# One decoder layer with a routed expert stage: router logits taken from wider projections, routing weights and running sums on GpSimd, the last result rows over two queues

## The chip, the cores and the metric

The kernel runs on one core of a Trainium2 chip. The metric is device microseconds of one execution, lower is better. Three runs of the kernel before gave 629.35, 629.41 and 630.78 us; their median, 629.41 us, is the number that counts. TensorE is called PE, VectorE DVE, ScalarE ACT, GpSimd POOL and SyncE SP.

## The reference

x is 64 sequences of 64 tokens of 128 features, so 4096 tokens. Three blocks follow each other:

```
x = x + attention(layernorm(x))                     # SELF: 16 heads of 8, causal
x = x + ff(cross_attention(layernorm(x), ctx))      # CROSS: keys and values from ctx (96 wide)
z = layernorm(x)
h = z + rotary_attention(rmsnorm(z, g1)) @ wo       # ROTARY, causal
n = rmsnorm(h, g2)
logits = n @ w_router                               # 8 experts
topw, topi = top_k(softmax(logits), 2); topw /= sum(topw)
out = x + h + sum over the 2 experts: topw * (silu(n @ wg) * (n @ wu)) @ wd
```

## The kernel before

The tokens are cut into 8 tiles of 512 tokens (4 sub-tiles of 128 rows). A tile goes through three jobs, SELF, CROSS and ROTARY; the 24 jobs are interleaved in a fixed order, tile t's ROTARY job last. A job has 4 pairs (two sequences each), so the first stage, the attention stage, walks through 96 pairs. For each pair PE computes scores into one PSUM area (`ps_s`), DVE takes their row maxima (L1444) and subtracts them (L1448), PE transposes the result (L1231), ACT takes exponentials (L1278), PE multiplies with the values (L1247) and DVE divides by the sums (L1458, L1460). The scores of the next pair may only be written once L1448 of this pair is done. I call the time from one L1444 to the next the period of a pair.

The rest of a job's work is cut into named steps. The table `STEPS` puts each step into a pair of an earlier or later job and into place 0 or 1 of that pair, so that it stands between the pair's fixed work; every engine walks through the same list and does its own part of each step. The steps of a tile's ROTARY job that matter here, all after its attention, are

- `v`: the values' projection, whose result ACT copies into `vbd`; `wo`: the output projection, to which DVE adds the normalised rows, giving `hres`; `st2` and `ap2`: the RMS norm (statistics on DVE, factors on POOL, rows on ACT);
- `hT`: PE transposes the normed rows, ACT copies them out; `lg`: PE multiplies them with the router's weights, ACT copies the logits out;
- `c0`, `c1`, `c2`: DVE finds the two largest logits, then which experts these are, then adds up how many rows each expert has so far (`sel`, `carried`);
- `w1`: one power on POOL, for the two experts' weights; `rk`: PE turns the running sums into ranks; `pl`: DVE turns ranks into row numbers and finishes the weights;
- `m0` to `m7`: POOL scatters the tile's rows into DRAM by expert with 8 indirect DMAs (L1676).

The second stage is 71 blocks of 128 rows of one expert each. In block j PE transposes the rows of block j + 3 (L824), does gate and up of block j + 2 (L834, 12 matmuls) and down of block j (L842, 6 matmuls); the rows were loaded by SP from where the moves put them, and POOL scatters the results of a block with one indirect DMA (L798, called y). The last tiles' steps, of which the attention stage has no room left for, stand between the blocks by the table `TAIL_AT`; there POOL's order, all in one queue, mixes scatters, moves, `w1`, `st2` and `ap2`. Blocks 0 to 32 (`FULL` is 33) need only rows of tiles 0 to 4; before SP may load block 33, every move of all tiles must have landed. Tiles 5, 6 and 7 are `LAST-2`, `LAST-1` and `LAST` in that table.

At the end SP loads the expert results of the last three tiles from DRAM, DVE adds them to the residual, and SP stores.

## Time and profile before

| what | us |
|---|---|
| median of three runs | 629.41 |
| the profiled execution | 625.43 |
| its span, from first to last instruction | 623.6 |
| PE busy in it | 558.8 |
| DVE busy | 468.2 |
| ACT busy | 386.4 |
| POOL busy | 259.8 |

The attention stage runs to about 442 us, the blocks from there to about 607 us, and the end takes the rest. Busy shares are averages over these stages. What an engine's work costs is read from the pairs or blocks in which another engine waits for it.

### The profile page before, as it was taken

The numbers are of one execution on the slowest core, as the hardware profiler recorded it, in microseconds if no ns is written. First come the engines' busy times: TensorE is split into PE (matmuls) and PEld (weight loads), VectorE is DVE, ScalarE is ACT, GpSimd is POOL, SyncE is SP. The second block draws the span as 40 slices with busy tenths as digits, with TensorE's granted clock in tenths as the row PEclk, the third lists the DMA queues.
The fourth block names the chain that finished last, engine by engine and source line by source line (L and its number), as shares of the span: only waits on it lengthen the run. The fifth ranks groups of instructions, "written<-read, shape, count | busy, mean of one in ns | idle before, by whom it ended". The sixth has DMA issues, their size and how long they took to land.

```text
span 623.6 us, 28754 instructions
## 1 busy us (share of the span) xinstructions
PE 558.8 (90%) x11801; PEld 449.6 (72%) x11801; DVE 468.2 (75%) x1147; ACT 386.4 (62%) x805; POOL 259.8 (42%) x365
## 2 busy tenths in 40 slices
PE   4899999899999988999999899887799999999990
PEld 2677767667666766676667666665699999999980
DVE  5888888788878799888998989899565673433552
ACT  2766667566656675658676555643666666676650
POOL 5111111111211144445365564737257777744551
PEclk9999999999999999999999999998999999999996
DMA  6323222201000101010010010110132123432445
GB/s 160 98 87 100 72 73 70 84 19 34 21 7 29 37 4 33 29 49 31 6 59 26 28 38 15 38 33 29 50 82 80 57 87 87 112 95 79 131 141 172
DMA packets 45215, 38.64 MB, mean 62 GB/s; under 512 B 11504, under 2 KB 37808, under 8 KB 45088
## 3 DMA queue, kind: packets, MB, share of 16 engines
q1 hardware_dynamic: 36688, 23.96, 13.4%
q0 software_dynamic: 4320, 8.92, 4.4%
q10 hardware_dynamic: 4080, 3.93, 2.1%
q8 instruction: 96, 1.57, 1.0%
q14 instruction: 31, 0.25, 0.1%
HBM read 18.75 MB, written 12.01 MB: 49 GB/s over the span
## 4 chain that ended last, share of the span: by engine, by line
PE 60%; DVE 22%; issue 6%; POOL 5%; ACT 3%; DMA 3%; SPq 0%; POOLq 0%; DVEq 0%; ACTq 0%
PE ps_s L834 13%; PE ring L1231 8%; PE ring L1185 7%; DVE rmax L1444 7%; PE ring L842 6%; DVE shifted L1448 6%; PE ps_s L1219 5%; PE ring L1247 5%; PE ring L1072 3%; PE ps_s L1200 2%; PE ring L1164 2%; PE ring L1078 2%; DVE stats L1468 2%; POOL moved_dram L1676 2%; PE ring L1160 2%
## 5 line engine op out<-in xcount | busy, mean ns | idle before, releaser
L1278 ACT ACTIVATE probsT<-ring 128x512 f32<-128x512 f32 x192 | 104.5, 594 | 112.8 <-PE ring L1231 111.9
L1444 DVE TENSOR_REDUCE rmax<-ps_s 128x16 f32<-128x1024 f32 x96 | 117.1, 1220 | 15.8 <-PE ps_s L1219 14.6
L1448 DVE TENSOR_TENSOR shifted<-ps_s,rmax 128x1024 f32<-128x1024 f32 x96 | 117.6, 1225 | 10.2 <-PE ring L1072 0.5
L1231 PEld LDWEIGHTS ring<-const,shifted 128*128 128x128 f32 x768 | 83.7, 142 | 42.4 <-issue 40.6
L1231 PE MATMUL ring<-const,shifted 128*128 128x128 f32 x768 | 106.9, 282 | 4.5 <-DVE room L1563 2.1
L931 DVE TENSOR_TENSOR room<-room,ps_s 128x384 f32<-128x384 f32 x71 | 39.3, 554 | 75.6 <-PE ring L842 57.0
L1247 PEld LDWEIGHTS ring<-vbd,probsT 128*32 128x32 f32 x6144 | 63.1, 110 | 42.3 <-issue 25.6
L798 POOL DMA_INDIRECT y_dram<-room x71 | 70.2, 988 | 53.0 <-DVE room L936 40.2
L834 PE MATMUL ps_s<-room 128*128 128x128 f32 x648 | 81.5, 276 | 1.4 <-issue 0.7
L1247 PE MATMUL ring<-vbd,probsT 128*32 128x18 f32 x6144 | 72.3, 187 | 8.4 <-issue 5.9
L834 PEld LDWEIGHTS ps_s<-room 128*128 128x128 f32 x648 | 76.7, 192 | 2.2 <-issue 1.4
L1676 POOL DMA_INDIRECT moved_dram<-moved,pos_i x56 | 55.7, 994 | 46.9 <-PE ps_s L1219 24.4
L1609 POOL TENSOR_TENSOR pt<-mv,small 128x4 f32<-128x4 f32 x24 | 4.8, 200 | 164.4 <-DVE mv L1473 164.4
L1219 PE MATMUL ps_s<-room,qT 32*64 32x256 f32 x1536 | 63.8, 394 | 2.8 <-DVE shifted L1448 2.1
L842 PE MATMUL ring<-w_exp,room 128*128 x426 | 59.1, 275 | 0.5 <-DVE room L936 0.5
L875 ACT ACTIVATE room<-w_exp 128x768 f32 x54 | 45.4, 843 | 19.5 <-issue 19.0
L842 PEld LDWEIGHTS ring<-w_exp,room 128*128 128x128 f32 x426 | 53.2, 192 | 0.7 <-issue 0.7
L1349 ACT ACTIVATE vbd<-ring 64x256 f32<-64x256 f32 x96 | 38.2, 398 | 13.0 <-PE ring L1078 12.1
L1458 DVE RECIPROCAL rden<-ring 128x16 f32<-128x16 f32 x96 | 23.8, 248 | 16.3 <-PE ring L1247 15.7
L896 ACT ACTIVATE room<-ps_s 128x384 f32<-128x384 f32 x71 | 33.7, 474 | 2.9 <-PE ps_s L834 2.9
L1609 POOL TENSOR_TENSOR rstd<-pt,small 128x4 f32<-128x4 f32 x32 | 33.1, 1035 | 2.5
L1200 PE MATMUL ps_s<-maskb,identb 32*64 32x256 bf16 (+1 forms) x1024 | 24.1, 256 | 8.1 <-DVE shifted L1448 6.7
(199 smaller groups left out, 912.9 us busy)
## 6 DMA issues: line engine op xcount, KB each, us to landing
room<-kS SPq DMA_DIRECT2D x92, 64.0 KB
room<-moved_dram SPq DMA_DIRECT2D x71, 65.0 KB, 1.9
room<-y_dram ACTq DMA_DIRECT2D x10, 256.0 KB, 3.1
room<-in_x SPq DMA_DIRECT2D x8, 256.0 KB, 4.2
cin<-in_ctx SPq DMA_DIRECT2D x8, 192.0 KB, 2.8
w_exp<-in_L_ffn_wg SPq DMA_DIRECT2D x8, 192.0 KB, 3.0
w_exp<-in_L_ffn_wu SPq DMA_DIRECT2D x8, 192.0 KB, 3.1
w_exp<-in_L_ffn_wd SPq DMA_DIRECT2D x8, 192.0 KB, 3.5
```

The lines of the kernel that those rows point to most:

```text
L798: G.indirect_dma_start(out=y_dram, in_=yb[r], in_offset=None, out_offset=bass.IndirectOffsetOnAxis(ap=xb[r].bitcast(I32)[:, E:E + 1], axis ...
L834: last = mm(bank[r][:, k * P:(k + 1) * P], w, xbT[r], start=True, stop=True)
L842: last = mm(y_bank[r], hh[r][:, k * P:(k + 1) * P], weights(e, W_DOWN + k * E, E), start=(k == 0), stop=(k == HC - 1))
L875: nc.scalar.activation(w_held[c % HELD], w, ACT.Copy).then_inc(w_copied, 1)
L1185: last = mm(ps_g[:, some], w, (cT if kind == CROSS and name == "k" else xT)[:, some], start=True, stop=True)
L1219: last = mm(ps_s[SEQ * b:SEQ * b + SEQ, g], qT[r][some, tok:tok + SEQ], kbd[r][some, :, tok:tok + SEQ], start=not causal, stop=True)
L1231: last = nc.tensor.transpose(ring[u.bank][:, k * P:(k + 1) * P], flat[:, c:c + P], ident)
L1247: last = mm(ring[u.bank][rows, c:c + 2 * (D + 1)], probsT[p % 2][:, k, rows], vbd[r][:, at:at + 2 * (D + 1)], start=True, stop=True)
L1278: nc.scalar.activation(probsT[p % 2][:, 4 * g:4 * g + 4, :], ring[u.bank][:].rearrange("p (k c) -> p k c", c=P), ACT.Exp, scale=SCALE)\
L1444: V.reduce_max(rmax[p % 2][:].rearrange("p (g k) -> p g k", g=GROUPS), ps_s, AX.X).then_inc(rmax_ready, 1)
L1448: V.tensor_tensor(shifted[p % 2][:].rearrange("p (g k) s -> p g k s", g=GROUPS), ps_s, rmax[p % 2][:].rearrange("p (g k) -> p g k", g=GROU ...
L1676: G.indirect_dma_start(out=moved_dram, in_=moved[b][:, k, s, :], in_offset=None, out_offset=bass.IndirectOffsetOnAxis(ap=pos_i[b][:, k, s: ...
```

## The change

Three parts come together. First, the router's logits no longer come from the normed rows: the router's matrix, with g2 folded in and multiplied by `wo` for the attention's part, is put beside the value projection (`w_values`, 136 columns instead of 128) and beside the output projection (`w_out`). 136 columns for four sub-tiles do not fit one PSUM bank, so `v` and `wo` each split into two steps, three sub-tiles and one (`vx`, `wox`). ACT copies the 8 extra columns of `v` into `of_rows`, POOL scales them back (`undo`), DVE adds them to the extra columns of `wo` (`unscaled`), POOL multiplies with the RMS factor (`logits`). The steps `hT` and `lg` are gone. Second, the weights of the two experts, the row numbers written beside them and the running sums go from DVE to POOL: `w1` is now six POOL instructions instead of one, `c2` six instead of none, and `c1` and `pl` lose work on DVE. Third, at the end SP loads the first expert's rows of the last three tiles and ACT the second's, and the last tile is added and stored in two halves, one by each queue. The two moments at which the tables put `c2` and `w1` are as before.

```diff
-         ROTARY: (((), ()), (("oT",), ("wo", "st2")), ((), ("ap2",)), ((), ("hT",)))},
+         ROTARY: (((), ()), (("oT",), ("wo", "wox", "st2")), ((), ("ap2",)), ((), ()))},
...
-         ROTARY: (((), ("lg",)), (("c0",), ("c1", "c2")), (("w1",), ("rk",)), (("pl",), ()))},
+         ROTARY: (((), ()), (("c0",), ("c1", "c2")), (("w1",), ("rk",)), (("pl",), ()))},
...
-    3: (("st2", LAST), ("hT", LAST - 1)),
+    2: (("wox", LAST), ("c2", LAST - 2), ("w1", LAST - 2)),
+    3: (("st2", LAST),),
     4: (("rk", LAST - 2),),
-    5: (("lg", LAST - 1), ("ap2", LAST)),
+    5: (("ap2", LAST),),
     6: (("pl", LAST - 2),),
-    7: (("c0", LAST - 1), ("hT", LAST)),
+    7: (("c0", LAST - 1),),
...
-    10: (("lg", LAST),),
...
     def choose_dve(dve, n):
...
-        V.tensor_tensor(gap[:], top[:, :, 1], top[:, :, 0], ALU.subtract).then_inc(gap_ready, 1)
...
-    def carry_dve(dve, n):
...
     def place_dve(dve, n):
...
-        V.tensor_copy(pos_i[r][:], pos_f[:])
...
-        V.tensor_copy(moved[r][:].bitcast(I32)[:, :, :, E], rows)
-        dve.wait_ge(weight_ready, t + 1)
-        in_turn(dve, V.tensor_scalar(wsum[:], w1st[:], 1.0, None, ALU.add))
-        in_turn(dve, V.reciprocal(moved[r][:, 0, :, E + 1], wsum[:]))
-        V.tensor_tensor(moved[r][:, 1, :, E + 1], w1st[:], moved[r][:, 0, :, E + 1], ALU.mult).then_inc(rows_known, 1)
+        V.tensor_copy(pos_i[r][:], pos_f[:]).then_inc(rows_known, 1)
...
+    def load_late(eng, k):
...
+        for t in range(TILES_A, TILES):
+            eng.dma_start(y_at(t)[k], late_rows(k, t)).then_inc(second_loaded[t - TILES_A] if k else y_loaded[t], 16)
...
+        def wide_out(name, n):
...
+            V.tensor_tensor(hres[:, subs, :], rows[:, :, 0:P], fres[t % 4][:, subs, :], ALU.add)
+            V.tensor_tensor(unscaled[t % 2][:, subs, :], rows[:, :, P:], of_rows[t % 4][:, subs, :], ALU.add)\
+             .then_inc(ring_drained[u.bank], 1)
...
             elif name == "w1":
-                G.tensor_tensor(w1st[:], base_e, gap[:], ALU.pow).then_inc(weight_ready, 1)
+                pool.wait_ge(top_ready, t + 1)
+                step(gap[:], top[:, :, 1], top[:, :, 0], ALU.subtract)
+                step(w1st[:], base_e, gap[:], ALU.pow)
+                step(wsum[:], w1st[:], one, ALU.add)
+                step(moved[b][:, 0, :, E + 1], wsum[:], minus_one, ALU.pow)
...
+                G.tensor_copy(moved[b][:].bitcast(I32)[:, :, :, E], rows)
+                step(moved[b][:, 1, :, E + 1], w1st[:], moved[b][:, 0, :, E + 1], ALU.mult, weight_ready)
+            elif name == "c2":
+                pool.wait_ge(hot_ready, t + 1)
+                step(carried[:, 0, :], region_at[:] if t == 0 else carried[:, SUB, :], no_rank[:], ALU.add)
+                step(sel[:], chosen[:, 0], chosen[:, 1], ALU.add)
+                for s in range(SUB):
+                    step(carried[:, s + 1, :], carried[:, s, :], sel[:, s, :], ALU.add,
+                         sel_ready if s == SUB - 1 else None)
...
             elif name in MOVES:
...
+                pool.wait_ge(weight_ready, t + 1)
```

On POOL, the stretch of the second stage from the third result scatter (block 2) on, before (a row is one instruction or several alike, out<-in by the program's names, and the shape):

```order
L798 DMA y_dram<-room 10112x128 x3
L1669 TENSOR_TENSOR w1st<-small,gap 128x4
L798 DMA y_dram<-room 10112x128
L1609 TENSOR_TENSOR pt<-mv 128x4
L1609 TENSOR_TENSOR pt<-pt,mv 128x4
```

The same place now:

```order
L820 DMA y_dram<-room 10112x128 x3
L1674 TENSOR_TENSOR carried<-carried,no_rank 128x8
L1674 TENSOR_TENSOR sel<-chosen 128x32
L1674 TENSOR_TENSOR carried<-carried,sel 128x8 x4
L1674 TENSOR_TENSOR gap<-top 128x4
L1674 TENSOR_TENSOR w1st<-small,gap 128x4
L1674 TENSOR_TENSOR wsum<-w1st,small 128x4
L1674 TENSOR_TENSOR moved<-wsum,small 128x4
L1750 CAST moved<-const 128x8
L1674 TENSOR_TENSOR moved<-w1st,moved 128x4
L820 DMA y_dram<-room 10112x128
L1674 TENSOR_TENSOR pt<-mv 128x4
```

Twelve instructions stand between the third and the fourth scatter where one stood; the same twelve stand ahead of the moves of tile 6 and of tile 7 where one stood.

On DVE, the end of `c1` and then `c2` of the first tile in the attention stage, up to the next pair's division, before:

```order
L586 TENSOR_REDUCE first_at<-keyed 128x4
L587 TENSOR_TENSOR chosen<-const,first_at 128x32
L592 COPY carried<-region_at 128x8
L593 TENSOR_TENSOR sel<-chosen 128x32
L595 TENSOR_TENSOR carried<-carried,sel 128x8 x4
L1563 TENSOR_TENSOR room<-ring,room 128x512
L1458 RECIPROCAL rden<-ring 128x16
```

And now:

```order
L598 TENSOR_REDUCE first_at<-keyed 128x4
L599 TENSOR_TENSOR chosen<-const,first_at 128x32
L1627 TENSOR_TENSOR room<-ring,room 128x512
L1509 RECIPROCAL rden<-ring 128x16
L1511 TENSOR_TENSOR att<-ring,rden 128x128
```

The six instructions of `c2` have left DVE, so that the next step follows `c1` at once.

## Rows read from the trace of the kernel before

**Rows 1.** The page: each engine's busy time, share of the span, instructions

```profile
PE 558.8 (90%) x11801; PEld 449.6 (72%) x11801; DVE 468.2 (75%) x1147; ACT 386.4 (62%) x805; POOL 259.8 (42%) x365
```

**Rows 2.** Windows: stretch, length, busy PE, PEld, DVE, ACT, POOL, PEclk, DMA

```profile
287.75:291.29 3.54, 3.52 (x114) 2.85 (x114) 2.99 (x4) 2.88 (x5) 2.51 (x3) 1.00 0.29 99
306.56:311.30 4.74, 4.74 (x95) 2.61 (x94) 4.60 (x8) 3.44 (x7) 1.97 (x2) 1.00 0.05 14
311.30:316.09 4.79, 4.79 (x105) 3.63 (x104) 4.55 (x15) 2.50 (x5) 2.81 (x5) 1.00 0.24 80
316.09:321.00 4.91, 4.30 (x104) 3.33 (x103) 4.63 (x14) 3.70 (x10) 2.67 (x6) 1.00 0.18 51
367.32:373.55 6.23, 6.23 (x128) 4.44 (x126) 5.68 (x22) 3.03 (x6) 3.55 (x4) 1.00 0.16 55
373.55:378.60 5.05, 4.56 (x115) 3.04 (x114) 4.60 (x17) 4.29 (x11) 3.61 (x9) 1.00 0.01 3
378.60:383.50 4.90, 4.39 (x122) 3.89 (x123) 4.51 (x14) 2.02 (x5) 1.70 (x2) 1.00 0.08 27
402.64:408.09 5.45, 5.45 (x116) 3.32 (x116) 4.91 (x8) 3.25 (x8) 4.93 (x6) 1.00 0.13 41
```

**Rows 3.** Timeline of DVE: start, length, what; one tile's gap, then its c2

```profile
411.85 1.06 DVE L572 TENSOR_TENSOR gap<-top 128x4 f32<-128x4 f32 x1
...
417.55 0.17 DVE L592 COPY carried<-carried 128x8 f32<-128x8 f32 x1
...
417.85 0.77 DVE L595 TENSOR_TENSOR carried<-carried,sel 128x8 f32<-128x8 f32 x4
```

**Rows 4.** Groups by line: busy, mean ns, idle before and who ended it

```profile
L1460 DVE TENSOR_TENSOR att<-ring,rden 128x128 f32<-128x128 f32 x96 | 28.0, 291 | 3.3
...
L1565 DVE TENSOR_TENSOR hres<-ring,fres 128x512 f32<-128x512 f32 x8 | 5.5, 681 | 0.0
...
L572 DVE TENSOR_TENSOR gap<-top 128x4 f32<-128x4 f32 x8 | 2.2, 278 | 0.3
```

**Rows 5.** Timeline of POOL from the third result scatter on

```profile
459.20 0.96 POOL L798 DMA_INDIRECT y_dram<-room  x1 [1.48 <-DVE room L936]
460.19 1.05 POOL L1669 TENSOR_TENSOR w1st<-small,gap 128x4 f32<-128x4 f32 x1
461.44 1.03 POOL L798 DMA_INDIRECT y_dram<-room  x1 [0.20 <-issue]
462.50 0.21 POOL L1609 TENSOR_TENSOR pt<-mv 128x4 f32<-128x4 f32 x1
462.79 0.20 POOL L1609 TENSOR_TENSOR pt<-pt,mv 128x4 f32<-128x4 f32 x1
...
465.19 1.03 POOL L798 DMA_INDIRECT y_dram<-room  x1 [0.80 <-POOL rstd L1609]
...
468.72 0.63 POOL L1665 COPY moved<-moved 128x512 f32<-128x512 f32 x1
470.74 1.00 POOL L1676 DMA_INDIRECT moved_dram<-moved,pos_i  x1 [1.40 <-DVE moved L616]
```

**Rows 6.** Chain that ended last, in order of time, near block 33

```profile
515.91 2.78 DMA moved_dram<-moved,pos_i
...
519.48 1.91 DMA room<-moved_dram
```

**Rows 7.** Timeline of PE: two waits, and the rows' transposes of block 33

```profile
122.34 0.64 PE L1072 MATMUL ring<-const,cin 128*96 128x128 f32 x4 [2.46 <-DMA cin<-in_ctx]
...
521.43 0.33 PE L824 MATMUL ring<-const,room 128*128 128x128 f32 x1 [1.34 <-DMA room<-moved_dram]
```

**Rows 8.** Windows, as in rows 2: just after the first wait of rows 7

```profile
123.07:126.48 3.41, 3.41 (x88) 2.62 (x81) 1.83 (x4) 0.90 (x2) 0.16 (x1) 0.50 0.02 5
```

**Rows 9.** Timeline of the end: SP's issues and DVE's additions

```profile
611.31 2.71 SPq L746 DMA_DIRECT2D room<-y_dram  x6
...
618.09 0.69 DVE L735 TENSOR_TENSOR room<-room 128x512 f32<-128x512 f32 x1 [1.68 <-DMA room<-y_dram]
```

More of the change, by code:

```diff
@@ L426, in _build @@
     warm = sb("warm", [P, 1])
-    logits = sb("logits", [P, SUB, EXPERTS])
+    logits = [sb(f"logits{r}", [P, SUB, EXPERTS]) for r in range(2)]
+    of_rows = [sb(f"of_rows{r}", [P, SUB, EXPERTS]) for r in range(4)]
+    unscaled = [sb(f"unscaled{r}", [P, SUB, EXPERTS]) for r in range(2)]
+    undo = [sb(f"undo{r}", [P, SUB]) for r in range(2)]
     top = sb("top", [P, SUB, EXPERTS])
@@ L539, in _build @@
     y_loaded = [sem(f"y_loaded{t}") for t in range(PARTS)]
+    second_loaded = [sem(f"second_loaded{t}") for t in range(TILES_A, TILES)]
     first_added = sem("first_added")
@@ L955, in combine_dve @@
         for t in range(TILES_A, TILES):
-            for k in range(2):
-                add_y(dve, t, k)
+            add_late(dve, t)
     block = ctx.enter_context(nc.Block())
@@ L1079, in values, with wide @@
             return last
+        def wide(ps_g, src, w, rest):
+            for k, s in enumerate(range(SUB - 1, SUB) if rest else range(SUB - 1)):
+                last = mm(ps_g[:, k * WIDE:(k + 1) * WIDE], src[:, s * P:(s + 1) * P], w[:], start=True, stop=True)
+            return last
         def drained(u):
@@ L1165, in use @@
                                   start=(k == 0), stop=(k == 1))
-            elif name == "lg":
-                for s in range(SUB):
-                    last = mm(ps_g[:, s * EXPERTS:(s + 1) * EXPERTS], hT[:, s * P:(s + 1) * P], w_r[:],
-                              start=True, stop=True)
             elif name == "rk":
@@ L1240, in attend @@
                 drained(used("v", n))
+            elif p == SUB - 1 and KIND_OF[n] == ROTARY:
+                drained(used("vx", n))
             free(u)
@@ L1339, in first_out, with wide_values_out @@
             last.then_inc(ring_drained[u.bank], 1)
+        def wide_values_out(u, n):
+            rest = u is used("vx", n)
+            subs = slice(SUB - 1, SUB) if rest else slice(0, SUB - 1)
+            act.wait_ge(ring_filled, u.filled())
+            rows = ring[u.bank][:, 0:(subs.stop - subs.start) * WIDE].rearrange("p (s c) -> p s c", c=WIDE)
+            nc.scalar.activation(of_rows[TILE_OF[n] % 4][:, subs, :], rows[:, :, P:], ACT.Copy)
+            v = vbd[n % 2][:].rearrange("p (s b k c) -> p b s k c", s=SUB, b=2, c=2 * (D + 1))
+            ps = rows[:, :, 0:P].rearrange("p s (k q d) -> p q s k d", q=2, d=D)
+            for b in range(2):
+                for q in range(2):
+                    last = nc.scalar.activation(v[SEQ * q:SEQ * q + SEQ, b, subs, :, q * (D + 1):q * (D + 1) + D],
+                                                ps[SEQ * b:SEQ * b + SEQ, q], ACT.Copy)
+            last.then_inc(ring_drained[u.bank], 1)
         def values_out(u, n):
@@ L1550, in use @@
                     dve.wait_ge(b2_added, t + 1)
-                elif name == "wo" and kind == ROTARY:
-                    wait(dve, base_ready, t)
-                    dve.wait_ge(third_rows, t + 1)
                 elif name in ("q", "qr"):
@@ L1595, in _ @@
         G = nc.gpsimd
-        eps5, eps6, neg_half, zero, base_e = [small[:, SUB * k:SUB * k + SUB] for k in range(5)]
+        eps5, eps6, neg_half, zero, base_e, one, minus_one = [small[:, SUB * k:SUB * k + SUB] for k in range(7)]
+        G.memset(one, 1.0)
+        G.memset(minus_one, -1.0)
+        G.memset(no_rank[:], 0.0)
         G.memset(eps5, 1e-5)
```

188 lines of the change are left out of this document (119 added, 69 removed).

## The prediction

> **What bounds the kernel now.** The page comes first: PE is busy for 90% of the span, DVE for 75%, POOL for 42% [rows 1]. These are averages over two stages with different limits, so I split them.
>
> In the attention stage I read periods, from one row maximum to the next, and set pairs that differ by one step beside each other [rows 2]. The lower limit is 3.54: at 287.75 tile 1's `hT` sits in a pair of 3.54 and costs nothing. Most later pairs are longer, and both PE and DVE are then nearly full: 6.23 with PE 6.23 and DVE 5.68 at 367.32. There the routing steps count. In the block stage PE is full, so everything between blocks costs its own length, except where the rows of block 33 are late.
>
> The second reading is POOL's timeline [rows 5]. From the first move of tile 5 at 470.74 the scatters and moves stand back to back: up to the last move of tile 7 at 515.91 there are 35 DMAs and two powers in 45.2 us, which at 1.25 for a power [rows 5] is 1.26 from one DMA to the next, with 0.96 to 1.03 of it busy. The move at 470.74 still waited 1.40, mostly for DVE's `pl`; behind it this queue has no such wait. The third is the chain [rows 6]: this last move lands 2.78 later, SP loads block 33's rows, 1.91, and PE, which had already stood still for 1.34, begins the transposes of block 33 at 521.43 [rows 7]. So POOL is idle for more than half of the span and yet, from 470 to 521, it sets when block 33 starts. An instruction added to POOL ahead of 515.91 moves all that follows.
>
> **The change, part by part.**
>
> *Attention stage: what leaves PE and DVE.* Six tiles (0 to 5) have their routing there.
> - `lg` and the gap of `c0`. The pair at 367.32 has both `lg` and `c0`; the pair at 311.30 is alike without them: 6.23 against 4.79. `c0` stays on DVE without its gap (mean 278 ns [rows 4]), so DVE's 5.68 less about 0.2 is the new limit, 5.5: 0.7 gained. Less where DVE is closer already; I take 0.5 to 0.7 for five tiles and 0.1 for the sixth: 3.0.
> - `c2`. It takes DVE from 417.55 to 418.62, 1.07 [rows 3]. In the pair at 373.55 (5.05) PE's 4.56 lies 0.5 below, so `c2` is worth 0.5 to 1.05 there, and I take 0.65; in two of the five pairs DVE alone sets the period, there 1.05: 4.0 together.
> - `pl` loses four of its seven instructions; four alike take 0.77 [rows 3]. Its pair at 378.60 has DVE 4.51 and PE 4.39 of 4.90, so 0.2 to 0.8 per tile: 2.4 for five.
> - `hT`. The pair with it at 402.64 (5.45) against 306.56 (4.74) without: 0.7; at 287.75 nothing. Over six tiles: 1.8.
>
> Sum of the gains 11.2.
>
> *What comes in.* The addition of `wo` on DVE becomes 384 and 128 columns with a small one behind each. 128x512 takes 681 ns, 128x128 291 [rows 4], so a fixed part of about 0.16; two more of it, cut by overlap, with the small ones: 0.35 (estimate). The pair with this step at 316.09 is DVE's (4.63 of 4.91), so it shows fully: six times, 2.1. The six is the count of tiles 0 to 5. Tile 6's stands just before the blocks and delays their start by another 0.35. ACT loses two copies of `hT` and `lg` and gets four more and two of logits: some 0.3 per tile, with 3.70 of 4.91 busy already at 316.09; I take 0.1 per tile, 0.6. The wider columns on PE (136 for 128, 8 matmuls) are worth under 0.1 per tile, counted as nothing. Attention stage: 11.2 − 2.1 − 0.6 = **−8.5**, then **+0.35**. Bounds: −4.5, if half of the gains fall away to the other engine of the pair, and −12.5, if every us that leaves DVE (about 2.1 per tile) shows and the split is hidden.
>
> *Block stage: what POOL gets.* No row shows these instructions on POOL; the nearest are its own small ones: 0.20 busy, 0.29 from one to the next [rows 5], and a power, 1.05, with 0.20 until what follows. `c2` is six steps: 1.75. `w1` is four of 0.29 (the cast of eight numbers counted as one) and two powers of 1.25, less the one power of before: 1.16 + 2.5 − 1.25 = 2.4. Together 4.1 per tile. What is late next:
> - Tile 5's, in block 2. POOL then reaches the end of `ap2`'s copy not at 469.35 (468.72 + 0.63) but, with 4.1 and 0.3 for the `logits` step, at 473.7, and the first move starts at about 474.0 for 470.74: the 1.40 of waiting is used up, and 3.3 are left.
> - Tile 6's and tile 7's stand in the stretch without any wait: 4.1 each.
>
> The last move is later by 3.3 + 4.1 + 4.1 = **11.5**. Bounds: 8.1, with 0.20 for each step and nothing between; 14, with as much as 0.80 behind a chain of steps, as ahead of the scatter at 465.19. I stay at the middle, since the steps are as the existing ones, one after the other on one semaphore.
>
> PE meanwhile saves `hT` and `lg` of tiles 6 and 7 between the blocks and stands still more: for ACT, whose `ap2` waits behind POOL's factors of tile 7 (4 later), and for `rk`, which waits for `sel` from POOL. All this lies in the wait for block 33, which is 1.34 now and would grow to about 7; neither gains nor costs there count.
>
> *The clock.* After PE's wait of 2.46 at 122.34 [rows 7] the granted clock is 0.50, so the lower level, for 3.41 us [rows 8]. With 7 us of standing still ahead of block 33 I expect this again, and in the blocks PE is the limit: half of 3.41, **+1.7**; bounds 0 and 2.5.
>
> *The end.* SP issues six loads in 2.71; DVE waits until 618.09 for tile 6's and adds two tiles in a row, four times 0.69 [rows 9], so the last store leaves at about 620.9 and the span ends at 623.6. With two queues the issue takes half, each tile's two loads come together, the last addition is halved, and the two stores go at once: I expect 0.8 from an earlier last landing with less addition behind it and 0.3 from the halves: **−1.1**; bounds −0.4 and −1.5. A page is against this. The Trainium skill (DMA: Bandwidth & Descriptors, "Issuing engines are not separate DMA queues") says that transfers issued by several engines run on the same 16 engines and that only issue time is saved. By that rule the loads' landing would stay and the end would gain 0.4, the sum 0.7 more. The trace cannot tell them apart, as all six come from one queue there.
>
> **Sum.** −8.5 + 0.35 + 11.5 + 1.7 − 1.1 = +3.95. Against the profiled execution: 625.43 + 3.95 = 629.4 (span 627.6). The median of the runs lies 4.0 above that execution, so I add the difference to it: 629.41 + 3.95 = 633.4.
>
> **Rivals.** 0.3%, 1.9 us, is about what a measurement of this kernel can tell from no change.
> - *POOL has room, and it gets faster.* If the twelve steps lay in POOL's gaps, the rows of block 33 would be no later and PE would keep what it saves between the blocks too, four steps like the four transposes at 122.34, 0.64 [rows 7], so 2.5: −8.5 + 0.35 − 2.5 − 1.1 = −11.75, 617.7. Against it: the queue has 1.40 of waiting in its last 45 us. It decides from a lateness of 7.5 down (−8.5 + 0.35 + 1.7 − 1.1); for 0.3% it would have to be 5.6 or less, or the attention stage give 10.5 and more with a lateness near 8. Chance 0.17.
> - *No measurable change.* Gains near 11 and lateness near 11, or no fall of the clock: 629.4 + 0 to 1. Speaks for it: three of my terms are close to cancelling. Chance 0.23.
> - *The pairs give little back.* PE and DVE both near full means that one takes the other's place, and ACT's longer copies come on top: −4.5 in place of −8.5, 637.4. Chance 0.15.
> - *POOL and DVE block each other.* The gap's subtraction once took 1.06 [rows 3], where the other seven, by the mean of 278, took 0.17 [rows 4]. If POOL's new instructions met DVE's remaining routing steps like that once or twice in each of five tiles, 0.9 each, 4.5 to 9 more: about 638 to 642. Against it: one in eight, and POOL's powers come after `c0` and `c1`, when DVE is at its maxima and subtractions. Chance 0.05.
>
> The Trainium skill (SBUF — State Buffer, "Who interferes with whom") has the rule behind the last: a DVE instruction with two SBUF inputs and a GpSimd instruction that reads SBUF share a port, and the second waits until the first is done. The one long gap agrees with it.
>
> The forecast itself has the remaining 0.40. Faster 0.17, same 0.23, slower 0.60. The range takes in the no-change case and most of the two slower rivals, and cuts off the fastest: 626 to 639.
>
> **What would show it.** In the profile after: the period of pairs with `c0`, `c1`, `pl` shorter by 0.2 to 1, the attention stage ending at about 434; the last move of tile 7 at about 519 (515.91 − 8.1 + 11.5), and PE waiting some 7 us ahead of block 33's transposes, which start at about 525; a granted clock of 0.50 behind it; the last store leaving 1 us earlier after the last scatter. I am wrong if PE does not wait there: then POOL's steps were shorter than its small ones are now, or the blocks are bound elsewhere.

## The result and the profile after

The changed kernel takes 646.99 us (median of 641.45, 644.53, 649.45 and 650.14), the kernel before, run beside it, 629.38: the ratio is 1.027, 95% interval 1.019 to 1.036. It is 17.6 us slower, where 4.0 slower was forecast (633.4), and lies outside the range. The profiled execution of after (644.53) has a span of 642.6 against 623.6, so 19.0 to explain. Cut at the same four places of both traces (starts of DVE's row maximum of a pair, of POOL's last move and of its last scatter), with the prediction's terms beside them:

| stretch | before | after | difference | predicted |
|---|---|---|---|---|
| start to the 50th row maximum (start-up and the first 12 jobs) | 217.56 | 218.44 | +0.9 | |
| from there to the last row maximum | 222.15 | 226.40 | +4.2 | −8.15, both together |
| from there to the last move of tile 7 | 76.20 | 89.86 | +13.7 | +11.5 |
| from there to the last scatter | 93.02 | 95.24 | +2.2 | +1.7 |
| from there to the end of the span | 14.65 | 12.61 | −2.0 | −1.1 |

The last three went as forecast, each a little further. The attention stage went the other way: 5.1 longer, where 8.15 less was forecast, and this is most of the miss. Not all of the 5.1 need be the change's doing: the kernel with only the end changed, whose attention stage is the one of before, takes 224.53 and 224.68 for the second stretch in its two profiles, 2.4 and 2.5 more than before. Their difference from before lies almost wholly ahead of the 58th row maximum; the 38 pairs behind it take 184.35 before, 184.50 and 184.59 there, and 186.24 in the changed kernel. So 1.9 of the 5.1 stand clear of such differences.

The page's line for the engines answers to [rows 1]. DVE has 7.6 us less to do, POOL 31.3 more, and PE's busy time is nearly the same. So the longer span is time in which PE stands still, 82.0 us (642.6 − 560.6) for 64.8; where it does, the line does not tell.

```profile
PE 560.6 (87%) x11708; PEld 449.8 (70%) x11708; DVE 460.6 (72%) x1084; ACT 387.3 (60%) x839; POOL 291.1 (45%) x488
```

The windows of single pairs (columns as in [rows 2]) answer to the pairs there and to their neighbours: with `c1` and without the sums on DVE (300.35, 378.88), the pair behind, which has `rk` and `pl` (304.44, 382.98), with the split `wo` (319.76), with `c0` and without `lg` (373.01). The last but one has the split `v` and a wait of its own; the last is a stretch of the lower clock around block 33's start.

```profile
300.35:304.44 4.09, 4.09 (x110) 2.40 (x108) 3.78 (x11) 2.98 (x7) 2.93 (x11) 1.00 0.02 4
304.44:310.08 5.64, 4.62 (x110) 3.85 (x108) 4.12 (x10) 2.65 (x6) 3.67 (x11) 1.00 0.00 0
319.76:325.22 5.46, 3.85 (x102) 3.07 (x100) 4.98 (x18) 4.38 (x15) 2.68 (x6) 1.00 0.08 23
373.01:378.88 5.87, 5.66 (x120) 3.72 (x120) 5.53 (x22) 3.03 (x6) 4.24 (x5) 1.00 0.20 70
378.88:382.98 4.10, 3.87 (x111) 2.73 (x112) 3.79 (x11) 3.30 (x12) 2.74 (x10) 1.00 0.02 4
382.98:390.11 7.13, 5.01 (x128) 4.24 (x127) 4.22 (x10) 3.71 (x9) 5.17 (x14) 1.00 0.04 12
244.08:250.74 6.66, 3.86 (x93) 2.87 (x94) 4.54 (x12) 4.62 (x15) 2.58 (x10) 0.82 0.00 0
538.47:545.30 6.83, 5.50 (x26) 5.50 (x27) 0.82 (x2) 2.18 (x5) 5.28 (x6) 0.50 0.40 110
```

The pair that lost the sums is 1.0 shorter (4.10 for 5.05 in [rows 2]), as DVE's 1.07 in [rows 3] promised. The pair behind it is 2.2 longer (7.13 for 4.90), and there neither PE (5.01) nor DVE (4.22) is full. What PE waits for is in its view of waits in the attention stage (290 to 395: us in total, times, longest):

```profile
PE ring L1202 <- POOLq L1679: 5.5, 3, 2.4
PE ring L1279 <- DVE unscaled L1580: 1.6, 1, 1.6
```

L1202 is the rank matmul `rk`, L1679 the end of POOL's running sums; the second line is an attend that waits once for the split addition of `wo`. POOL's timeline around the longest of the three shows why they end late. The two `undo` steps are the end of the next tile's layer norm, eleven steps long, done at 341.0; behind them in the queue stands a move, and only then, at 342.68, the sums, though DVE had `chosen` ready at 341.2. So the move holds them up, not the layer norm. PE starts the rank matmul at 344.45:

```profile
340.52 0.20 POOL L1674 TENSOR_TENSOR undo<-rboth,pt 128x4 f32<-128x4 f32 x1 [0.18 <-POOL shift L1674]
340.80 0.20 POOL L1674 TENSOR_TENSOR undo<-undo,rstd 128x4 f32<-128x4 f32 x1
341.61 1.04 POOL L1769 DMA_INDIRECT moved_dram<-moved,pos_i  x1 [0.61 <-DVE chosen L599]
342.68 0.21 POOL L1674 TENSOR_TENSOR carried<-carried,no_rank 128x8 f32<-128x8 f32 x1
342.98 0.25 POOL L1674 TENSOR_TENSOR sel<-chosen 128x32 f32<-128x32 f32 x1
343.31 1.04 POOL L1674 TENSOR_TENSOR carried<-carried,sel 128x8 f32<-128x8 f32 x4
```

PE's timeline has this wait and, among others, four more: one in the pair at 244.08, two in the block stage, and the start of block 33 that answers to [rows 7].

```profile
248.49 1.06 PE L1279 MATMUL ring<-vbd,probsT 128*32 128x18 f32 x64 [2.57 <-DVE room L1627]
...
344.45 0.41 PE L1202 MATMUL ring<-sel,const 128*128 128x32 f32 x2 [2.38 <-POOLq L1679]
...
476.06 0.30 PE L846 MATMUL ring<-const,room 128*128 128x128 f32 x1 [3.62 <-ACT room L912]
...
506.31 0.64 PE L1202 MATMUL ring<-sel,const 128*128 128x32 f32 x2 [4.10 <-POOLq L1679]
...
539.80 0.48 PE L846 MATMUL ring<-const,room 128*128 128x128 f32 x1 [4.28 <-DMA room<-moved_dram]
```

In the block stage POOL's timeline answers to [rows 5]: from the third result scatter to the first move of tile 5.

```profile
464.45 0.96 POOL L820 DMA_INDIRECT y_dram<-room  x1 [1.43 <-DVE room L960]
465.43 0.21 POOL L1674 TENSOR_TENSOR carried<-carried,no_rank 128x8 f32<-128x8 f32 x1
...
467.62 0.20 POOL L1674 TENSOR_TENSOR gap<-top 128x4 f32<-128x4 f32 x1 [0.53 <-POOL carried L1674]
...
470.42 0.20 POOL L1674 TENSOR_TENSOR moved<-w1st,moved 128x4 f32<-128x4 f32 x1
471.42 1.06 POOL L820 DMA_INDIRECT y_dram<-room  x1 [0.80 <-DVE room L960]
...
480.20 1.00 POOL L1769 DMA_INDIRECT moved_dram<-moved,pos_i  x1 [0.31 <-DVE pos_i L611]
```

Sums and weights take 465.43 to 470.62, 5.19 in all, and the scatter behind them starts 0.80 later. The move at 480.20 waits 0.31 for what had cost 1.40: the room is used up, as forecast. The chain of waits then runs as in [rows 6], only later: the last move at 534.70, its landing, SP's load, PE at 539.80, and behind it blocks at half pace.

```profile
534.70 2.33 DMA moved_dram<-moved,pos_i
...
537.82 1.94 DMA room<-moved_dram
...
539.80 0.48 PE ring L846
540.28 2.56 PE ps_s L856 x12
```

The end answers to [rows 9]:

```profile
632.33 1.28 SPq L751 DMA_DIRECT2D room<-y_dram  x3
632.36 1.32 ACTq L751 DMA_DIRECT2D room<-y_dram  x3
635.77 0.69 DVE L758 TENSOR_TENSOR room<-room 128x512 f32<-128x512 f32 x1 [7.25 <-DMA room<-y_dram]
...
637.17 0.69 DVE L758 TENSOR_TENSOR room<-room 128x512 f32<-128x512 f32 x1
...
639.41 0.76 DVE L763 TENSOR_TENSOR room<-room 128x256 f32<-128x256 f32 x2
639.87 0.37 SPq L770 DMA_DIRECT2D out<-room  x1
640.21 0.40 ACTq L770 DMA_DIRECT2D out<-room  x1
```

Issuing the six loads takes 1.3 in place of 2.71, and from the first issue to the span's end it is 10.2 (642.55 − 632.33) in place of 12.3. Tile 6's first addition, at 637.17, stands 4.84 behind the first issue, in place of 6.78 (618.09 − 611.31 in [rows 9]).

### The profile page after: what moved, and what is told of

Read it like the earlier page. It is cut to its first block, busy times and chain, and to the rows that moved or that the text cites. A ratio compares the mean times of both kernels' runs of the same rounds, so it can differ in the third digit from the quotient of the medians.

```text
span 642.6 us, 28789 instructions
## 1 busy us (share of the span) xinstructions
PE 560.6 (87%) x11708; PEld 449.8 (70%) x11708; DVE 460.6 (72%) x1084; ACT 387.3 (60%) x839; POOL 291.1 (45%) x488
## 3 DMA queue, kind: packets, MB, share of 16 engines
q1 hardware_dynamic: 36000, 23.04, 12.6%
## 4 chain that ended last, share of the span: by engine, by line
PE 57%; DVE 16%; POOL 10%; issue 8%; ACT 5%; DMA 3%; POOLq 0%; DVEq 0%; SPq 0%; ACTq 0%
PE ps_s L856 14%; PE ring L1261 8%; PE ring L1215 7%; PE ring L864 6%; PE ring L1279 6%; PE ps_s L1249 5%; DVE rmax L1495 5%; DVE shifted L1499 4%; POOL moved_dram L1769 2%; PE ps_s L1230 2%; PE ring L1095 2%; PE ring L1198 2%; POOL rstd L1674 2%; DVE stats L1519 1%; ACT xh L1331 1%
## 5 line engine op out<-in xcount | busy, mean ns | idle before, releaser
L1261 PE MATMUL ring<-const,shifted 128*128 128x128 f32 x768 | 108.2, 285 | 2.2 <-issue 2.1
L1279 PE MATMUL ring<-vbd,probsT 128*32 128x18 f32 x6144 | 73.6, 188 | 17.7 <-issue 7.0
L856 PE MATMUL ps_s<-room 128*128 128x128 f32 x648 | 85.9, 285 | 1.5 <-issue 0.6
L856 PEld LDWEIGHTS ps_s<-room 128*128 128x128 f32 x648 | 80.8, 201 | 2.2 <-issue 1.6
L1249 PE MATMUL ps_s<-room,qT 32*64 32x256 f32 x1536 | 65.1, 396 | 2.4 <-DVE shifted L1499 1.6
L864 PE MATMUL ring<-w_exp,room 128*128 x426 | 60.7, 281 | 0.5 <-DVE room L960 0.5
L864 PEld LDWEIGHTS ring<-w_exp,room 128*128 128x128 f32 x426 | 55.0, 197 | 0.7 <-issue 0.7
L912 ACT ACTIVATE room<-ring 128x128 f32<-128x128 f32 x71 | 19.6, 276 | 24.2 <-PE ring L846 21.6
L1215 PE MATMUL ring<-xT,w_f 128*128 128x512 f32 x64 | 30.9, 605 | 0.7 <-ACT xT L1452 0.7
```

The costliest lines, as they stand in the source:

```text
L856: last = mm(bank[r][:, k * P:(k + 1) * P], w, xbT[r], start=True, stop=True)
L864: last = mm(y_bank[r], hh[r][:, k * P:(k + 1) * P], weights(e, W_DOWN + k * E, E), start=(k == 0), stop=(k == HC - 1))
L1215: last = mm(ps_g[:, some], w, (cT if kind == CROSS and name == "k" else xT)[:, some], start=True, stop=True)
L1249: last = mm(ps_s[SEQ * b:SEQ * b + SEQ, g], qT[r][some, tok:tok + SEQ], kbd[r][some, :, tok:tok + SEQ], start=not causal, stop=True)
L1261: last = nc.tensor.transpose(ring[u.bank][:, k * P:(k + 1) * P], flat[:, c:c + P], ident)
L1279: last = mm(ring[u.bank][rows, c:c + 2 * (D + 1)], probsT[p % 2][:, k, rows], vbd[r][:, at:at + 2 * (D + 1)], start=True, stop=True)
```

## The experiments

Two theories were put against each other first. Theory Q: POOL's queue, served in order, brings the sums to PE too late, and this is what the attention stage lost. Theory W: the wider projections cost it. Differences of pairs and stretches below are between profiled executions, ratios are of the timed runs against the kernel before on the same chip.

**Sums back on DVE** (after, with `c2` on DVE as before):

```diff
+            elif name == "c2":
+                carry_dve(dve, n)
...
-            elif name == "c2":
...
-                step(sel[:], chosen[:, 0], chosen[:, 1], ALU.add)
-                for s in range(SUB):
-                    step(carried[:, s + 1, :], carried[:, s, :], sel[:, s, :], ALU.add,
```

> The changed kernel with the running sums (six additions per tile) given back to DVE; wide logits, weights on POOL and the end stay. Theory Q (POOL's queue serves the sums too late, and PE's rank matmul waits for them): the three long pairs of the changed kernel (5.64, 7.00, 7.13 us) go back to about 4.7 (5.5 less together), the four pairs that had lost about 1 us each get it back (4 more), the last move of tile 7 comes 5 us earlier, and part of the clock's fall goes: about 638 us. Theory W (the wide projections with the split addition on DVE cost what the attention stage lost; POOL is only late in the block stage): the attention stage stays as long or gets 4 longer, the block stage gives back 5: 645 to 647 us.

643.22 us, ratio 1.021 (1.015 to 1.027). The time lies between the two theories. The waits for the sums go, and two of the long pairs with them (5.64 to 4.34, 7.00 to 4.27); the pairs that had gained lose it again (4.09 to 5.07), and from the last row maximum to the last move it is 84.09 in place of 89.86: so far as theory Q has it. The third long pair does not go back: it takes 7.39 for 7.13, as PE waits 1.54 there for ACT's `h1T`, and the clock falls. And the attention stage did not get shorter: its last row maximum starts at 446.78, later than after's 444.84. So Q is half of the story at most. Two pairs stand out; here they are, the first with a wait of PE of 3.54, the second behind it, with the clock at 0.54 of full speed:

```profile
242.58:249.60 7.02, 3.25 (x93) 2.41 (x94) 5.37 (x17) 4.63 (x15) 2.14 (x6) 0.95 0.00 0
249.60:256.25 6.65, 6.65 (x112) 4.54 (x113) 3.61 (x8) 2.08 (x4) 2.45 (x5) 0.54 0.04 12
```

**Sums and weights back on DVE** (wide logits and the end remain):

```diff
-                step(w1st[:], base_e, gap[:], ALU.pow)
-                step(wsum[:], w1st[:], one, ALU.add)
-                step(moved[b][:, 0, :, E + 1], wsum[:], minus_one, ALU.pow)
...
+                G.tensor_tensor(w1st[:], base_e, gap[:], ALU.pow).then_inc(weight_ready, 1)
```

> The changed kernel with running sums and weights both on DVE as before; what is left of the change is the wide logits and the end over two queues. Theory Q: the attention stage ends within about 1 us of the kernel before, block 33's rows come within 2 us of it, the end gives 1 to 2 us: 627 to 630 us. Theory W: the attention stage is still about 5 us longer than before, the end gives 1 to 2: 632 to 636 us.

636.76 us, ratio 1.012 (1.005 to 1.018), 1.008 by the medians. The median is just above theory W's range, but the four executions go from 628.08 to 642.31, and the lowest is the profiled one; by its trace the last row maximum comes 2.8 later than before (442.49), between the theories. So this run does not decide between them. The last row maximum to the last move is 76.55, as before (76.20), so the 13.7 are split into 5.8 for the sums (89.86 − 84.09), 7.5 for the weights (84.09 − 76.55) and 0.35. This holds to about 2 us: the kernel with the end alone has 76.11 and 78.17 for the same stretch in its two profiles. In the attention stage what the wide logits do can now be read alone. The five pairs that lost `lg` are 0.1 to 0.3 shorter; five pairs with the split `wo` are 0.2 to 0.35 longer; the pair with the first wait (6.83 for 5.64) and the one at 415.60 (7.98 for 7.04) are longer, with PE busy for 3.06 and 3.95 of them; the 38 pairs together take 186.83, 2.3 more than with the end alone:

```profile
241.18:248.01 6.83, 3.06 (x94) 2.45 (x95) 5.37 (x17) 4.62 (x15) 2.04 (x5) 1.00 0.00 0
248.01:252.12 4.11, 4.11 (x115) 2.94 (x115) 3.83 (x11) 1.86 (x4) 0.85 (x1) 1.00 0.01 4
...
415.60:423.58 7.98, 3.95 (x108) 2.95 (x108) 6.82 (x28) 2.47 (x11) 0.69 (x4) 0.71 0.02 4
```

**The end alone** on the kernel before:

```diff
-        for t in range(TILES_A, TILES):
-            load_y(sp, t)
+        load_late(sp, 0)
...
+        load_late(act, 1)
+        store_half(act, 1)
```

> The kernel before with the end's loads and stores over two queues and the halved last addition, and nothing else. By the changed kernel's rows (12.61 us from the start of the last scatter's issue to the end of the span, for 14.65) 2.0 us less: 627.4 us. By the prediction's term 1.1 less: 628.3. If only the issue time is saved, 0.4 less: 629.0.

628.39 us, ratio 0.995 (0.991 to 0.999). Last scatter to end: 12.72 for 14.65, so 1.9 gained. From the first load's issue it is 10.3, as in the changed kernel. All profiles with the new end have 12.6 to 13.0 there; the other one with the old end, the next kernel's, has 14.15, so the gain is 1.2 to 2.1.

This kernel also shows how far two executions of one attention stage lie apart. The first row is a pair of the kernel before, the second the same pair here. The program is the same in both, and a wait of PE for DVE stands ahead, of 2.10 and of 2.09 us:

```profile
247.72:251.82 4.10, 4.10 (x116) 2.93 (x115) 3.83 (x12) 1.86 (x4) 1.38 (x2) 1.00 0.02 5
...
247.69:253.46 5.77, 5.77 (x111) 3.45 (x110) 4.00 (x13) 1.91 (x4) 1.38 (x2) 0.56 0.05 14
```

The granted clock was 0.50 for 6.83 us from 248.43 on. In the second profile of this kernel the pair takes 6.01, at 0.54.

**Sums and weights on POOL alone** (the kernel before, with the logits and the end as they were):

```diff
-            elif name == "c2":
-                carry_dve(dve, n)
...
+            elif name == "c2":
...
+                    step(carried[:, s + 1, :], carried[:, s, :], sel[:, s, :], ALU.add,
+                         sel_ready if s == SUB - 1 else None)
```

> The kernel before with the running sums and weights on POOL and nothing else: logits by their own transposes and matmuls, the end over one queue. Theory Q: long waits of PE for the sums in some attention pairs and block 33 some 13 us late with a fall of the clock: 642 to 648 us. Theory W: the attention stage gains about 7 to 8 us from DVE's lighter pairs, the block stage loses 11.5 and 1.7: about 635 us.

642.76 us, ratio 1.018 (1.012 to 1.023): theory Q's number. The pair with the sums is 4.15, the pairs behind it 5.57, 6.27 and 6.61 for 4.70, 4.70 and 4.90, and the last move comes 89.68 after the last row maximum. So POOL's part alone costs 11 us (642.76 − 631.69, the kernel before on that chip). By the times the wide logits come on top of this; in the attention stage the traces do not show a sum: the 38 pairs take 186.92 here, 186.83 with the wide logits alone and 186.24 with both.

What makes PE wait in the wide kernels was open. The row of PE there, in the kernel with sums and weights back on DVE, is

```profile
246.56 0.73 PE L1299 MATMUL ring<-vbd,probsT 128*32 128x18 f32 x64 [3.55 <-DVE room L1649]
```

and names DVE's addition of a `wo` that this attend does not use. But PE's results go through a ring of four banks, in the order of the steps. The wide `v` and `wo` each take two banks, `hT` and `lg` take none any more; by the program's list of users this attend (job 13, pair 1) takes the bank behind `wo` of job 12 now, before it was the bank behind the transposes of its own pair. DVE drains that `wo` only behind `c1` and `c2`. PE waited for the same addition before too, but one step later, in the transposes behind this attend, and for 2.10.

**Another bank**: the kernel with wide logits and the end alone, where two attends skip banks.

```diff
+    skipped = [0]
...
-        bank = len(uses) % BANKS if bank is None else bank
+        skipped[0] += {("att", 13, 1): 1, ("att", 22, 1): 2}.get(key, 0)
+        bank = (len(uses) + skipped[0]) % BANKS if bank is None else bank
```

> The kernel with wide logits and the end alone (sums and weights on DVE), where the attends of two pairs (job 13, pair 1 and job 22, pair 1) skip one or two banks of PE's ring of four, so that they take the bank of a v and not that of the wo before it; nothing else differs. Theory R (the two extra ring users of the wide projections bring an attend onto the bank of wo, which DVE drains only behind its routing steps): PE's waits of 3.52 and 3.81 us there fall to 1 to 2, the pairs of 6.83 and 7.98 come back to about 5.6 and 7.0, the attention stage is 2 us shorter, and no fall of the clock follows the first. Theory C (ACT's longer copies of v make PE wait there): both waits stay within 0.3 us.

629.76 us, ratio 1.000 (0.997 to 1.003), for 1.012 with the same instructions on the other banks. That the bank made PE wait there, as theory R has it, is shown: the wait of 3.55 is cut into 0.97 and 1.28, now for ACT, the pair is 5.64 again, and the one of 7.98 is 7.36, where 7.0 was expected.

```profile
248.36 0.73 PE L1302 MATMUL ring<-vbd,probsT 128*32 128x18 f32 x64 [0.97 <-ACT vbd L1407]
...
251.57 0.66 PE L1284 MATMUL ring<-const,shifted 128*128 128x128 f32 x4 [1.28 <-ACT cT L1477]
```

What the two waits cost the kernel is not shown. The two pairs are 1.8 shorter, but the attention stage is not 2 us shorter, as theory R has it: from the 50th row maximum to the last it takes 225.70 here and 225.38 there. In this profile the clock fell for 3.41 at 232.66, ahead of the first place, and for 13.65 at 427.21. By the medians the two kernels, run on two chips, lie 7.0 apart. The profiled execution with the 3.55 had no fall of the clock behind that wait and a span of 626.1 at a mean granted clock of 0.976, below this kernel's profiled 630.3 at 0.969; its other three took 634.2, 635.3 and 640.3 at 0.960 to 0.968. All ten with the other bank lie between 626.1 and 630.9. No trace of those three is on record, so whether falls of the clock behind the wait made them long stays open.

**Moves behind the sums** of the same pair (after, attention stage):

```diff
-    if place == 1:
-        yield from MOVES_AT.get((n, p), ())
     if n == N_JOBS - 1:
...
+    if place == 1:
+        yield from MOVES_AT.get((n, p), ())
```

> The changed kernel with the moves of a pair behind the other steps of that pair on POOL (so behind the sums) in the attention stage; the block stage is as it was. Theory Q (a move that waits for its pair and takes 1.0 us stands ahead of the sums on POOL): PE's waits for the rank matmul, 1.02, 2.38 and 2.12 us, fall by about 1.4 each, to 0 to 1; the pairs of 5.64, 7.00 and 7.13 come to 4.7 to 5.8; together 3 to 4 us less, about 643 us. If it is the layer norm's powers ahead of the sums and not the move, the waits shrink by 0.3 at most: 646 to 647 us.

648.15 us, ratio 1.027 (1.021 to 1.033), and the waits were 1.02, 2.46 and 2.12: unchanged. The edit did not do what it was for, as the timeline shows: with a move in every pair, it is now the move of the pair before that stands ahead of the sums (at 339.74, the sums behind it at 340.81). In this profile the clock fell behind both long waits, and the two pairs that took 7.00 and 7.13 in after take 10.02 and 10.07:

```profile
339.79:349.81 10.02, 7.55 (x108) 6.67 (x107) 4.27 (x10) 2.66 (x6) 7.06 (x15) 0.66 0.05 15
```

**End over two queues, sums of tiles 0 to 4 on POOL** (the kernel before, with the moves of a pair behind its other steps as in the experiment ahead):

```diff
+ON_POOL = 5
...
+        if t < ON_POOL:
+            return
...
+            elif name == "c2" and t < ON_POOL:
```

> The kernel before with the end over two queues, and the running sums of tiles 0 to 4 alone on POOL, with the moves of a pair behind them; tiles 5 to 7 keep them on DVE, so the block stage is as before; logits and weights as before. Theory Q: the pairs with the sums are 1 us shorter each (as in the two kernels that had all sums on POOL: 4.1 for 5.06), PE does not wait for them, since no move stands ahead: 4 us less than the kernel with the end alone, 1% under the kernel before, 623 to 625 us. If the sums come late for the rank matmul in spite of it, the pairs that follow give the gain back: 628 us.

629.23 us, ratio 0.999 (0.997 to 1.002): the second branch. The same move stood ahead of the sums, the pairs are 4.15 and then 5.57 and 6.84, and the 38 pairs take 188.35, 3.8 more than with the end alone, with two falls of the clock among them.

**No move ahead of the sums** (after):

```diff
+MOVE_SLOTS[1] = MOVE_SLOTS[2] = (0, 1, 2, 3, 4, 5, 7, 7)
```

> The changed kernel with the seventh move of tiles 1 and 2 put one pair later, so that no move stands on POOL ahead of the sums in the two pairs where PE waited longest for them (2.38 and 2.12 us; at the third place, 1.02, none stood there); nothing else differs. Putting the moves behind the other steps of their pair had left these waits, since the move of the pair before then stood there. Theory Q (POOL's order decides: the move with its start-up costs 1.1 to 1.7 ahead of the sums): both waits fall to about 1.0, the pairs of 7.00 and 7.13 to about 5.7, 2.6 us less in all, 644 us. If the sums' own length on POOL decides and the move does not matter: waits stay over 2, 647 us.

The trace says yes. In POOL's timeline the sums stand directly behind the layer norm and start 0.24 after DVE's `chosen`:

```profile
346.84 0.20 POOL L1675 TENSOR_TENSOR undo<-undo,rstd 128x4 f32<-128x4 f32 x1
347.28 0.20 POOL L1675 TENSOR_TENSOR carried<-carried,no_rank 128x8 f32<-128x8 f32 x1 [0.24 <-DVE chosen L600]
```

PE's timeline has the rank matmul behind it:

```profile
349.04 0.41 PE L1203 MATMUL ring<-sel,const 128*128 128x32 f32 x2 [1.01 <-POOLq L1680]
```

There PE waits 1.01 for 2.38; at the other place it waits 1.5 for 2.12, and no more for POOL but for ACT's `h1T`, as with the sums on DVE. The pairs of 7.00 and 7.13 are 5.65 and 6.58, and the 38 pairs from the 58th row maximum to the last take 184.46, as before the change (184.35), for 186.24 in after. The time does not confirm it: 644 was expected and it is 648.51 us, ratio 1.024 (1.018 to 1.030), but the profiled execution is 6.9 later than before's at the 50th row maximum already, ahead of all that the edit touches, 4.5 of it in a pair in which PE stands still for 3.2 at 60 us without a releaser in the trace, with a fall of the clock behind.

**Rank half a pair later** (the mixed kernel, no move ahead of the sums):

```diff
-         ROTARY: (((), ("lg",)), (("c0",), ("c1", "c2")), (("w1",), ("rk",)), (("pl",), ()))},
+         ROTARY: (((), ("lg",)), (("c0",), ("c1", "c2")), (("w1",), ()), (("rk",), ("pl",)))},
...
+MOVE_SLOTS[1] = MOVE_SLOTS[2] = (0, 1, 2, 3, 4, 6, 6, 7)
```

> The kernel before with the end over two queues and the sums of tiles 0 to 4 alone on POOL, and, unlike the mixed kernel ahead of it, with the rank matmul half a pair later and the place computation behind it in the next half, and with no move ahead of the sums. Theory Q: the four pairs that lose the sums are 1.0 us shorter each and PE no longer waits for POOL (the 0.97, 1.29 and 1.80 us of the mixed kernel go), so the attention stage is 4 us shorter than before and the whole 622 to 624 us, 1% under the kernel before. If the wait only moves with the rank matmul, or PE and DVE are the limit of the next pair, 627 to 629 us.

627.99 us, ratio 0.996 (0.993 to 0.999): as the end alone, so the sums on POOL brought nothing. PE no longer waits for POOL, but three neighbouring pairs take 15.25, for 14.50 (5.06, 4.70, 4.74) before, and PE is busy nearly throughout; the 38 pairs take 186.79, 2.2 more than with the end alone:

```profile
297.09:301.24 4.15, 4.15 (x110) 2.50 (x110) 3.84 (x10) 3.62 (x8) 2.55 (x9) 1.00 0.01 4
301.24:306.43 5.19, 5.15 (x114) 4.41 (x114) 3.62 (x6) 2.32 (x6) 1.89 (x6) 1.00 0.01 3
306.43:312.34 5.91, 5.91 (x103) 3.73 (x103) 5.63 (x15) 3.88 (x8) 0.93 (x1) 1.00 0.00 0
```

**Weights of tiles 0 to 4 on POOL**, with the end over two queues; and the end alone once more beside it:

```diff
+        if t < ON_POOL:
+            cast.then_inc(rows_known, 1)
+            return
...
+            elif name == "w1" and t < ON_POOL:
```

> The kernel before with the end over two queues and the routing weights of tiles 0 to 4 alone on POOL, where no scatter of results stands in its queue yet; sums on DVE, logits as before, tiles 5 to 7 as before. Theory Q: DVE's place step loses four small instructions, in the two kernels that differ in the weights alone 0.36 and 0.43 us for the pairs of 4.70, so 1.5 to 2 us in all, and nothing waits for POOL: 626 to 627 us, that is 1.5 to 2 under the kernel with the end alone. Theory L (PE is as full as DVE, what leaves one is taken by the other): within 1 us of the kernel with the end alone.

> The kernel before with the end over two queues and nothing else, for the second time, on the chip and in the rounds of the kernel with the early weights, to be compared with it: 2 us under the kernel before, as the first time its profile gave (12.72 us from the last scatter to the end, for 14.65).

627.52 us, ratio 0.995 (0.992 to 0.998), beside 628.27, ratio 0.997 (0.994 to 1.000), for the end alone. The two pairs are 4.14 and 4.21 for 4.70, as expected, but the 38 pairs together are 0.5 shorter (184.10 for 184.59): theory L, within what can be told. The ratio is no lower than the end alone had the first time (0.995); the end is what is sure in it.

**The named causes taken away** (the change, with sums and weights on POOL for tiles 0 to 4 alone, the two attends on another bank, no move ahead of the sums); its edits are those shown for the single ones.

> The changed kernel with each cause found so far taken away: sums and weights on POOL for tiles 0 to 4 alone (the block stage has POOL's queue as before), no move ahead of the sums in the two long pairs, and the two attends on the bank of a v. Wide logits and the end as in the change. If these causes are all of it (lateness of POOL in the block stage 13.7 and the clock behind it 2.2, the ring 2, the moves 2.6): 647 less 20, 626 to 628 us, under the kernel before by the end's 2 us. If the wide projections cost more by themselves (their addition of wo, 0.2 to 0.5 a pair, and the waits for the sums that are left, 1 us in three pairs): 629 to 632 us.

631.04 us, ratio 1.001 (0.997 to 1.005), 1.003 by the medians: the second branch, 629 to 632. All but 0.6 to 1.9 of the 17.6 is gone, and from the last row maximum to the last move it is 77.81. But the new end is in this kernel (12.62 from the last scatter on) and its gain does not show, so 2 to 4 us are left that the named causes do not hold. The 38 pairs take 186.60, for 184.59 with the end alone, with two waits of 1.0 for the sums, one of 1.5 for ACT that the clock fell behind, and the split `wo` in them. At block 33 PE waits 3.72 and the clock falls for 3.41; from the last move to the last scatter it is 94.13, for 92.97 with the end alone.

## Why the prediction missed

**What bounds the kernel** was read rightly in the block stage. POOL's queue sets when block 33 starts, and lateness there came through in full.

**Lateness of POOL, 11.5, measured 13.7.** The steps were 0.20 to 0.25 each, 0.28 to 0.33 apart, and the powers 1.05, as the estimate had them. It missed what stands around a chain of steps: 0.53 ahead of the weights, and 0.80 ahead of the scatter behind, where a scatter behind a power had 0.20. That makes 4.57 per tile (by so much the lateness grows from tile 5's first move to tile 6's, and again to tile 7's) for 4.1; the 0.80 was the upper bound in the text. Tile 5's first move is 4.3 late, for 3.3.

**The clock, 1.7, measured 2.2.** It fell at the start of block 33 as forecast, for 6.83 us and not 3.41 (last window above), from 1.3 ahead of the start on. Not all of it belongs to POOL's lateness: with sums and weights back on DVE PE still waits 3.48 there, the clock falls for 3.41, and the stretch is 94.17. That PE's waits of 3.62 and 4.10 earlier in the blocks cost nothing by themselves was right: the last move did not wait for them. One wait of 7 was forecast; three came, and the one ahead of block 33 is 4.28.

**The end, −1.1, measured −2.0**, and −1.9 alone. By the Trainium skill (DMA: Bandwidth & Descriptors, "Issuing engines are not separate DMA queues") issue time alone is saved. The trace bears this out in part: 1.4 of issue went (2.71 to 1.3), and tile 6's first addition stands 1.9 nearer to the first issue (4.84 for 6.78); where the other 0.5 comes from is not shown. The 0.4 worked out from that rule was too low, as the issue alone shrank by more. The halves gave 0.1 and not 0.3: from that addition to the span's end it is 5.4 for 5.5.

**The attention stage, −8.5, is the step that failed.** It came to +4.2 from the 50th row maximum on, of which +1.9 lie in the 38 pairs that can be compared; of the forecast gain nothing was left. By its terms:
- `c2` leaving DVE: −4.0 forecast; the four pairs where it can be seen lost 0.96, 0.98, 0.95 and 0.74. The gain was real in its pair. But the text followed the sums only as they left DVE. That they now end later, behind a move in POOL's queue, and that `rk` stands on PE in the next pair, it counted for the blocks alone. PE's 5.5 in three waits gave it back. The experiment without the move took the two long ones to 1.0 and, for POOL, to nothing: the move's share is shown. The 1.0 that is left, as at the place that never had a move ahead, fits POOL's own length for the sums (1.67 from 342.68 to their end, for 1.07 on DVE) and what leads to them; no run takes these apart.
- `lg` and the gap: −3.0 forecast, −1.4 measured in five pairs. With both lighter, PE's 5.66 and DVE's 5.53 of 5.87 are both near full; the pair gained 0.36, not 0.7.
- `hT`: −1.8 forecast; in the kernel with the wide logits alone −0.4 over five pairs that had it and the five ahead of them.
- `pl`: −2.4 forecast; in the kernel with the early weights 0.5 in two of its pairs, but 0.5 in all over the stretch, since later pairs were longer (6.04 for 5.50 in one, with the clock at 0.91).
- The split `wo`: +2.1 forecast, +1.55 measured in five pairs. Not seen was that the split takes a bank of PE's ring: two attends came to wait for DVE, 1.0 to 1.2 and 0.9 in their pairs. The other bank showed this. After one wait of PE of this kind the clock fell (6.65 for 4.11 in the pair behind), after another it did not.
- ACT's longer copies: +0.6 forecast. Not seen was a reader of ACT's results: with the wide logits PE waits 1.54 at one place for `h1T`, where it waited 0.91, and the pair is 5.56 for 4.90. Why `h1T` comes later was not tried.

So the rival "the pairs give little back" was nearest in kind, but its bound of −4.5 was still a gain: a moved step was counted as gone, and its result's new date was not followed to its reader. The rival with port contention did not happen: no small step on POOL was long, and DVE's long ones are as few as before (the gap's 1.06 and two of 1.13 and 0.58 then; 1.19 for two and 1.63 for one now, each beside a large addition or copy on POOL). "POOL has room" is refuted by the block stage, and in the attention stage room was not the question, for the two long waits order was. Lateness and clock together came within 2.7 of their terms, the end within 0.9.

**Open**: what makes up the 2 to 4 us that are left with the named causes taken away, and what the two waits for the ring cost in executions without a trace. Also why PE stands still for 2 to 3 us near 60 us, without a releaser, in some executions. It is in the profiles of after and of four other kernels with work moved to POOL, and not in those of before and of the kernels with POOL as it was; it is not in all with work on POOL. Whether the change has a part in it was not tried.

## What to carry to other kernels

When a step moves to an idle engine, write down what stands ahead of it in that engine's queue at that moment, when its result is ready, and who reads it next; idle share says nothing on this. When a step is split or dropped, list again who follows whom on every rotating buffer: a new neighbour is a new wait. In pairs where two engines are both near full, count a gain only over a stretch of several pairs, and hold it against two profiles of unchanged code: here those lie up to 2.5 us apart over 46 pairs.

## What the runs showed of the hardware

The same wait of PE need not have the same price. Of 3.54 and 3.55 in two kernels with alike work there, one was followed by a granted clock of 0.50, the lower level of 1.2 GHz, for 6.83 us, and the pair behind took 6.65; the other was followed by none, and the pair took 4.11. It holds for shorter waits and for the same instructions too: behind 2.10, 2.09 and 2.10 us in three profiles of one attention stage the clock fell in two, and the pair took 4.10, 5.77 and 6.01.

A small DVE instruction can wait for a large one on POOL. The gap of 1.06 in [rows 3] starts at 411.85 and ends when POOL's addition does (411.62 + 1.26 = 412.88):

```profile
411.62 1.26 POOL L1686 TENSOR_TENSOR qT<-room 128x512 f32<-128x512 f32 x1 [1.78 <-DVE room L1568]
```

The Trainium skill (SBUF — State Buffer, "Who interferes with whom") has it that a DVE instruction with two SBUF inputs and a GpSimd instruction that reads SBUF exclude each other, and whoever comes first goes through. This row agrees. In the changed kernel the gap is on POOL, and the next DVE instruction of the kind pays instead (L585, two that take 1.19 together at 417.98, beside the same addition at 417.76).
